# Attention scores from two float32r pieces, two heads side by side in 64-row strips

**Trace summary.** One profiled execution on the slowest core, in us unless ns is written; L12 is line 12 of the kernel. 1 busy time (PEld: TensorE's weight loads), 2 busy tenths in 40 slices (PEclk: granted clock), 3 DMA queues, 4 the chain that ended last, 5 costly groups with the idle time before them and its releaser, 6 DMA issues.

```text
span 801.0 us, 14032 instructions
## 1 busy us (share of the span) xinstructions
PE 784.9 (98%) x4987; PEld 472.6 (59%) x4987; DVE 603.6 (75%) x1641; ACT 409.4 (51%) x862; POOL 336.4 (42%) x347
## 2 busy tenths in 40 slices
PE   8999989999999999999999999999999999999998
PEld 3677545544545566555756655665666646565675
DVE  6868968888998778587796878669586778869413
ACT  4523444756465455446373654646365445646462
POOL 4495056766241169458234227818702013112120
PEclk9999999999999999999999999999999999999999
DMA  8962523433243636242161634424060464210021
GB/s 263 283 179 80 158 69 89 177 76 112 79 148 97 160 112 179 81 134 81 29 194 37 151 99 123 169 70 141 5 201 25 102 153 108 66 42 15 3 79 54
DMA packets 66357, 88.59 MB, mean 111 GB/s; under 512 B 7360, under 2 KB 34880, under 8 KB 66288
## 3 DMA queue, kind: packets, MB, share of 16 engines
q1 hardware_dynamic: 66288, 87.70, 37.5%
HBM read 49.71 MB, written 37.98 MB: 109 GB/s over the span
## 4 chain that ended last, share of the span: by engine, by line
PE 89%; DVE 5%; issue 2%; POOL 1%; ACT 1%; DMA 1%; SPq 0%; DVEq 0%; ACTq 0%; POOLq 0%
PE o_bank L1271 16%; PE banks L1190 14%; PE banks L1253 14%; PE banks L1176 14%; PE banks L1160 13%; PE banks L1134 7%; PE banks L1143 3%; PE banks L1219 3%; PE banks L1257 2%; POOL x_sb L923 1%; DVE part_max L1479 1%; DVE banks L1482 1%; ACT probs L1057 1%; PE banks L1124 1%; DVE row_max L1471 1%
## 5 line engine op out<-in xcount | busy, mean ns | idle before, releaser
L1057 ACT ACTIVATE probs<-banks 128x512 f32<-128x512 f32 (+1 forms) x608 | 309.0, 585 | 289.1 <-PE banks L1257 136.2
L1253 PE MATMUL banks<-q_st,k_st 99*128 99x512 bf16 (+3 forms) x768 | 208.8, 327 | 2.9 <-DVE row_max L1482 0.7
L1190 PE MATMUL banks<-k_st,q_st 96*128 96x512 bf16 (+3 forms) x768 | 208.6, 327 | 1.1 <-DVE row_max L1474 0.4
L1479 DVE TENSOR_REDUCE part_max<-banks 128x1 f32<-128x512 f32 x256 | 159.4, 677 | 6.8 <-PE banks L1190 6.2
L1482 DVE CUSTOM_DVE_ANT_0 banks<-banks,tri,part_max 128x512 f32<-128x512 f32 (+2 forms) x192 | 108.7, 622 | 51.4 <-PE banks L1190 50.9
L1271 PE MATMUL o_bank<-probs,v_sb 128*17 128x512 f32 (+3 forms) x1536 | 133.2, 487 | 0.0
L1160 PE MATMUL banks<-xnT,w_sb 128*128 128x256 f32 x512 | 131.5, 383 | 0.5 <-DVE row_max L1471 0.5
L1482 DVE CUSTOM_DVE_ANT_0 banks<-banks,tri 128x512 f32<-128x512 f32 (+2 forms) x192 | 102.0, 578 | 28.9 <-PE banks L1190 28.8
L1176 PE MATMUL banks<-w_sb,hT 128*128 128x256 f32 x512 | 121.7, 382 | 0.0
L1253 PEld LDWEIGHTS banks<-q_st,k_st 99*128 99x128 bf16 x768 | 70.5, 97 | 73.1 <-ACT probs L1057 16.6
L1190 PEld LDWEIGHTS banks<-k_st,q_st 96*128 96x128 bf16 x768 | 69.0, 98 | 68.8 <-issue 19.5
(11 more groups left out here) (106 smaller groups left out, 788.4 us busy)
## 6 DMA issues: line engine op xcount, KB each, us to landing
term_scratch<-pieces SPq DMA_DIRECT2D x84, 256.0 KB, 3.1
q_st<-term_scratch SPq DMA_DIRECT2D x16, 768.0 KB, 6.0
k_st<-term_scratch SPq DMA_DIRECT2D x16, 768.0 KB, 8.4
y_scratch<-o_norm SPq DMA_DIRECT2D x31, 256.0 KB, 2.4
gates<-gate_scratch SPq DMA_DIRECT2D x24, 256.0 KB, 6.3
acc<-in_x SPq DMA_DIRECT2D x8, 512.0 KB, 3.9
rope_sb<-y_scratch SPq DMA_DIRECT2D x15, 256.0 KB
out<-acc SPq DMA_DIRECT2D x7, 512.0 KB, 2.9
```

The lines of the kernel that those rows point to most:

```text
L1057: nc.scalar.activation(probs[:, h:h + shared(k), PROBS_AT[u]:PROBS_AT[u] + w], bank, ACT.Exp, scale=SCALE).then_inc(s_out, 1)
L1190: last = nc.tensor.matmul(bank[:, d], q_st[0:KROWS, at, h + d, i * P:(i + 1) * P], k_st[0:KROWS, at, h + d, c * HALF:c * HALF + w], start= ...
L1253: last = nc.tensor.matmul(bank[:, i], k_st[0:SROWS, at, h + i, j * P:(j + 1) * P], q_st[0:SROWS, at, h + i, q0:q0 + w], start=(i == 0), st ...
L1479: ins = nc.vector.tensor_reduce(part_max[:, h, at:at + 1], bank[:, 0:w], AX.X, ALU.max)
```

**Timings so far.**

- time, median of 3: 803.04 us (801.26 to 803.17)
- profiled execution, span: 801.0 us
- TensorE (PE) busy: 784.9 us, 98%
- VectorE (DVE) busy: 603.6 us, 75%
- ScalarE (ACT) busy: 409.4 us, 51%
- GpSimd (POOL) busy: 336.4 us, 42%
- TensorE instructions: 4,987 matmuls, 4,987 weight loads

**Computes.**

```python
q, k = rope(q), rope(k)
att = jnp.einsum('bhqd,bhkd->bhqk', q, k) / scale
att = jnp.where(mask, att, -jnp.inf)          # causal
att = jax.nn.softmax(att, axis=-1)
y = jnp.einsum('bhqk,bhkd->bhqd', att, v)
...
h = jax.nn.relu(jnp.einsum('nd,ibd->nib', xf, w1b) + b1b)   # chosen blocks only
y = jnp.einsum('nib,dib->nd', h, w2b) + b2
...
x = x + attention(xn) + ffn(xn)
```

**Change tried.** q and k are split into two pieces instead of three, a high part written as float32r and the float32 remainder, and three products of pieces are kept instead of six: 3 x 16 = 48 rows a head, with two rows for the pieces of the maximum 50. Two heads lie in one stack, at rows 0 and 64, and their matmuls carry a tile position for a strip of 64 rows. The two heads of a strip pair go to two neighbouring banks, (0, 1), (2, 3) or (4, 5), and one instruction of ScalarE (and of VectorE where no mask is needed) reads both; the seventh bank is left to single fills. The mask of every diagonal unit is now added by TensorE, in two 64-row steps; the late mask on VectorE is gone. The split of the maximum moves from five GpSimd instructions to two of VectorE, and two of the five steps of the GpSimd chain that prepares q and k go. The schedule counts a change between strips, columns and full-height matmuls as 230 columns, and feed-forward tiles are cut into four parts.

```diff
-NTERM = 6
-NPIECE = 3
+NTERM = 3
+NPIECE = 2
+STRIP = 64
-Q_PIECE = (0, 1, 2, 0, 1, 0)
-K_PIECE = (0, 0, 0, 1, 1, 2)
+Q_PIECE = (0, 1, 0)
+K_PIECE = (0, 0, 1)
...
+PAIR = 2
+FPARTS = 4
+def parts(w):
+    return 1 if w <= QTR else 2
...
+SWITCH = 230
...
+    def free_pairs():
+        return sum(max(free[at], free[at + 1]) <= clock for at in range(0, BANKS - 1, PAIR))
...
-        q_st = sb("q_st", [P, STACKS, GH, T], BF16)
-        k_st = sb("k_st", [P, STACKS, GH, T], BF16)
+        q_st = sb("q_st", [P, STACKS, PAIR, T], F32R)
+        k_st = sb("k_st", [P, STACKS, PAIR, T], F32R)
...
-CHAIN = ("sin", "cos", "add", "high", "rest", "mid", "low")
+CHAIN = ("sin", "cos", "add", "high", "rest")
...
             def max_unit(n, k, p):     # TensorE
...
+                each = GH // MAX_PARTS[k] // PAIR
+                pair = free_pair("max", n, k, p)
+                for d in range(each):
+                    for s in range(PAIR):
+                        rows = slice(s * STRIP, s * STRIP + KROWS)
+                        last = nc.tensor.matmul(pair[:, s, d * w:(d + 1) * w], q_st[rows, at, p * each + d, i * P:(i + 1) * P],
+                                                k_st[rows, at, p * each + d, c * HALF:c * HALF + w], start=(d == 0),
+                                                stop=(d == each - 1), tile_position=(s * STRIP, 0))
                 last.then_inc(m_fill, 1)
...
             def score(n, k, p):        # TensorE
...
+                mask = diagonal(c, j)
+                for d in range(each):
+                    for s in range(PAIR):
+                        rows = slice(s * STRIP, s * STRIP + SROWS)
+                        last = nc.tensor.matmul(pair[:, s, d * w:(d + 1) * w], k_st[rows, at, p * each + d, j * P:(j + 1) * P],
+                                                q_st[rows, at, p * each + d, q0:q0 + w], start=(d == 0),
+                                                stop=not mask and d == each - 1, tile_position=(s * STRIP, 0))
                 if mask:
...
+                    for step in range(2):
+                        for s in range(PAIR):
+                            rows = slice(s * STRIP, (s + 1) * STRIP)
+                            eye = eye_halves[rows, step, None, :].broadcast_to([STRIP, each, P])
+                            last = nc.tensor.matmul(squares[:, s], tri_halves[rows, step, :], eye, start=False,
+                                                    stop=(step == 1), tile_position=(s * STRIP, 0))
...
             def exp(n, k, p):          # ScalarE
...
+                heads = banks[:, at:at + PAIR, 0:each // PAIR * w].rearrange("p b (c w) -> p c b w", w=w)
+                to = probs[:, p * each:(p + 1) * each, PROBS_AT[u]:PROBS_AT[u] + w]
+                nc.scalar.activation(to.rearrange("p (c b) w -> p c b w", b=PAIR), heads, ACT.Exp, scale=SCALE).then_inc(s_out, 1)
...
             def max_unit(n, k, p):     # VectorE
...
+                if half and c == 0:
+                    nc.vector.tensor_reduce(part_max[:, p * PAIR:(p + 1) * PAIR, at], banks[:, first:first + PAIR, 0:w],
+                                            AX.X, ALU.max).then_inc(m_out, 1)
                     return
+                for d in range(each):
...
+                    ins = nc.vector.tensor_tensor_reduce(bank, bank, tri[:, HALF - w:HALF], 1.0, least, ALU.add, ALU.max, to)
```

More of the change, by code:

```diff
@@ L8 @@
 F32 = mybir.dt.float32
+F32R = mybir.dt.float32r
 BF16 = mybir.dt.bfloat16
@@ L88, in ffn @@
 def ffn(b, *tiles):
-    return [("ffn", b, t, part) for t in tiles for part in range(2)]
+    return [("ffn", b, t, part) for t in tiles for part in range(FPARTS)]
 def proj(b, *halves):
@@ L187, in width, with score_parts, slots @@
     return (c + 1) * HALF - max(c * HALF, j * P)
[L190 to L197, removed]
+def score_parts(k):
+    return parts(width(k))
+def slots(n_parts):
+    return PAIR if n_parts == 1 else 1
 def regions():
@@ L266, in pump, with held @@
             pool_free = max(pool_free, todo[0]) + POOL[todo[1][0]]
[L267 to L270, removed]
+            pooled[todo[1]] = pool_free + GATED
     def engine_of(kind):
         return "scalar" if kind in ON_S or kind == "score" else "vector"
+    def held(engine):
+        return sum(reader[i] == engine and free[i] > clock for i in range(BANKS))
@@ L275, in may_fill, with turn_to @@
+    def free_pairs():
+        return sum(max(free[at], free[at + 1]) <= clock for at in range(0, BANKS - 1, PAIR))
     def may_fill(kind):
-        engine = engine_of(kind)
-        held = sum(reader[i] == engine and free[i] > clock for i in range(BANKS))
-        return min(free) <= clock and held < MOST
+        if kind in ("max", "score"):
+            return free_pairs() and held(engine_of(kind)) + PAIR <= MOST
+        return min(free) <= clock and held(engine_of(kind)) < DENSE_MOST
+    def turn_to(new):
+        nonlocal clock, mode
+        clock += SWITCH if mode != new else 0
+        mode = new
@@ L280, in fill, with take_banks, alone @@
+    def take_banks(what, at, n):
+        before[what] = [user[i] for i in range(at, at + n) if user[i] is not None]
+        bank[what] = at
+        for i in range(at, at + n):
+            user[i], reader[i] = what, engine_of(what[0])
     def fill(what, columns):
         nonlocal clock
-        at = min(range(BANKS), key=lambda i: free[i])
+        turn_to("dense")
+        def alone(i):
+            return i == BANKS - 1 or free[i ^ 1] > clock
+        able = [i for i in range(BANKS) if free[i] <= clock]
+        at = max(able, key=alone) if able else min(range(BANKS), key=lambda i: free[i])
@@ L283, in fill, with fill_pair @@
         clock = max(clock, free[at]) + columns
-        if user[at] is not None:
-            before[what] = user[at]
-        bank[what], user[at], reader[at] = at, what, engine_of(what[0])
-        return at
-    def read(what, at, columns):
+        take_banks(what, at, 1)
+        return at
+    def fill_pair(what, columns):
+        nonlocal clock
+        turn_to("strips")
+        at = min(range(0, BANKS - 1, PAIR), key=lambda i: max(free[i], free[i + 1]))
+        clock = max(clock, free[at], free[at + 1]) + columns
+        take_banks(what, at, PAIR)
+        return at
@@ L290, in read @@
+    def read(what, at, columns, n=1):
         engine = engine_of(what[0])
         ready[engine] = max(ready[engine], clock + LATE) + columns
-        free[at] = ready[engine] + FREED
+        for i in range(at, at + n):
+            free[i] = ready[engine] + FREED
     def do_max():
-        nonlocal maxed, heads, wide
+        nonlocal maxed, heads
         what = maxima[maxed]
-        k = what[2] // GH
+        n, k = what[1:3]
         i, c, w = MAXU[k]
         order.append(what)
-        wide = w > P
@@ L301, in do_max @@
         maxed += 1
[L302 to L313, removed]
-        order.append(what)
[L315 to L322, removed]
+        each = GH // MAX_PARTS[k]
@@ new lines, in do_max, with do_score @@
+        heads += each
+        at = fill_pair(what, w * each // PAIR)
+        read(what, at, 190 + each * 5 * w // 2 if i > 3 and c == 0 else each * (5 * w // 2 + 310), PAIR)
+        if k in (3, NU - 1):
+            to_place[n, k // 4 and 1] = ready["vector"] + GATED
+    def do_score():
+        nonlocal scored
+        what = scores.pop(0)
+        n, k = what[1:3]
+        order.append(what)
+        each = GH // score_parts(k)
+        scored += each
+        columns = each // PAIR * (width(k) + (2 * P if diagonal(*UNITS[k]) else 0))
+        read(what, fill_pair(what, columns), 11 * each * width(k) // 5 + 230, PAIR)
@@ L346, in do_run, with pool_done @@
             chores.append((clock, scored + 8, ("norm", (stop - 1) // NU, 0 if stop % NU else 1)))
+    def pool_done(*what):
+        return pooled.get(what, clock + 1) <= clock
     def work_ready(what):
-        return what[0] != "ffn" or what[1] == 0 or gated.get((what[1], what[2] // 2, FB // 2 - 1), clock + 1) <= clock
+        kind, b = what[0], what[1:2] != () and what[1]
+        if kind == "ffn" and b:
+            t, part = what[2:]
+            return pool_done("gate", b, t // 2, part) and pool_done("bias", b, t // 4)
+        if kind == "proj" and (b or what[2] >= 2) and what[3] == 0:
+            n = 4 * b + what[2] - 2
+            return n < 2 or pool_done("rest", n // 4, n % 4)
+        if kind == "xnT" and b:
+            return pool_done("xn", b, 2 * what[2] + 1)
+        if kind == "chosenT" and b:
+            return founds.get(b, clock + 1) <= clock
+        return True
     def do_work(works):
-        nonlocal clock, wide
+        nonlocal clock
         what = works.pop(0)
@@ L357, in do_work @@
         order.append(what)
-        wide = what[0] != "maxT"
         if what[0] == "ffn":
[L360 to L373, removed]
+            if what[3] == 0:
+                free[fill(what[:3], COST["ffn"])] = float("inf")
+            else:
+                turn_to("dense")
```

(154 more changed lines are left out.)

294 lines of the change are left out of this document (109 added, 185 removed).

**Predicted.** TensorE, busy 785 of 801 us, was taken to bound the kernel: 803 - 112 (pairs) + 12 (mask) + 38 (shape changes) + 10 (waits) = 751, said as 750 us; range 715 to 798, or about 855 if pairs save nothing.

**Outcome.**

| | before | after |
|---|---|---|
| median | 802.85 us (801.26 to 803.17, 4 runs) | 872.14 us (869.01 to 875.16, 4 runs) |
| profiled span | 801.0 us | 868.0 us |
| TensorE busy | 784.9 us | 810.8 us |
| TensorE not busy in the span | 16.1 us | 57.2 us |
| granted TensorE clock, mean | 0.998 | 0.963 |

The account below looks back on a forecast made before the run.

Parts of the forecast that it names:

- 12 us for the mask: Causal mask of every diagonal unit, now done by TensorE in two half-height steps: 28 us instead of 16, so 12 us more.
- A pair of heads takes what one head took: Maxima and scores (q times k): two heads in 64-row strips work side by side, so 224 us become 112.
- 420 changes of shape at 0.09 us: TensorE going between strips and full-height work: 640 pair fills in runs of about three, two changes a run, 38 us.
- 10 us of new waits: Three fixed bank pairs serving both readers, with VectorE loaded over 80% of the new time: 10 us allowed.
- float32r streams like bfloat16: Matmuls of q times k: float32r streams a column as fast as bfloat16, a condition for 224 us becoming 112.
- The other side, 855 us: Pairs of heads save almost nothing, through half-pace float32r or unhidden weight loads (0.28 us a pair): about 855 us; slower, chance 0.18.

**Why the prediction was wrong.**

The forecast was 750 us: 112 us saved by letting two heads share the array, 12 us for the mask, 38 us for changes of shape, 10 us for waits. It came out at 872 us. The saving came; two costs that were sized too small ate it. The larger one by the rows, and so the main cause of the slowdown, is that TensorE pays for each change between 64-row strips and full-height matmuls, 433 times, about 0.1 us on either side: a four-matmul dense block that took 0.87 us takes 1.06 us between strips, and a pair of heads 0.34 instead of 0.24 us behind dense work. At 0.19 us that is 82 us. Waits and the slow clock that goes with them come second, with some 40 us of idle time and up to 30 us of slow clock more than before.

- *A pair of heads takes what one head took.* That held, where pairs follow each other. A pair of 512 columns goes by in 0.24 us, where two heads took 0.44; with the medians for the narrower widths, the pairs alone need 143 instead of 255 us, 112 us less.
- *420 changes of shape at 0.09 us.* The number held (433), the price did not, and this step failed. It was read off two matmuls ahead of a value product, 0.53 us instead of 0.44, so off one side of a change to column tiles. Behind that value product the next start followed in 0.22 us, as elsewhere, so nothing was paid there; between strips and full height the block behind the change pays as much as the block ahead. By the starts on both sides a change costs 0.19 us, and the term is 82 us, not 38.
  Runs in which the number of changes moved give less. With the dense work cut to one strip, TensorE's busy time at full clock fell by 0.13 us for each change that went, but the dense matmuls then ran among the heads. With a 16-column full-height matmul ahead of each pair fill, 827 changes came on top and the kernel took 976 us; with the same small matmul in a strip it took 912. Of the 0.13 us for each change added, 0.09 us is left when that control is taken off. So that a change costs time is shown; the size that these runs give is 0.09 to 0.13 us, and none of them isolates it, while the rows of this kernel show 0.19 us.
  The Trainium skill, "TensorEngine Tiling (Array Packing)", Key Properties, says that a change of tiling mode drains the engine; the trace agrees, with 0.1 us on either side.
- *10 us of new waits.* This step failed too. TensorE was not busy for 57 us instead of 16, and ran 64 us at 1.2 GHz instead of 3. With VectorE's maxima halved the kernel took 859 us, with ScalarE's exponentials halved as well 835: the two readers of the paired banks are worth 37 us, in gaps and slow clock, and neither does it alone. The forecast saw VectorE's load as over 80% of the new time and allowed 10 us for it. A schedule that prices the change at 0.19 us gave back another 22 us (850 us); these two gains were not measured together.
- *12 us for the mask.* It took 18 us more, some of it the change of shape behind it: the four mask matmuls of a 128-column pair take 0.22 us in the median ahead of dense work, and 0.10 ahead of another pair.
- *float32r streams like bfloat16.* Nearly so in wide matmuls only: at full height 512 columns took 0.23 us against 0.22, but 128 columns 0.112 against 0.055. At full height, one head after the other and with an order made for it, the same kernel took 889 us; maxima, scores and dense work there need 59 us more of TensorE's time than with bfloat16. So the strips are not the fault of the new form but its cure: against float32r at full height they gain 17 us, or 39 us with the schedule that knows the price.
- *The other side, 855 us.* The time ended near it, but not by its way: neither slow streaming in the strips nor weight loads are to be seen at 0.24 us a pair.

The terms as measured, -112 for the pairs, +82 for the changes, +18 for the mask (some of it changes), +2 for value products, +40 for idle time, sum to +30 us; the spans differ by 67. The slow clock can fill up to 30 of the other 37: 64 us at half the full clock lose 32 us at most, and before it was 3 us at that level. With 0.09 us a change the sum would be -13 us, and 50 us would stay open even after the clock. What is left was not isolated, and neither was which of the two terms, changes or waits, the forecast had more wrong: 44 us for the changes by the rows, 30 to 60 for waits and clock.

The run with both readers halved says the same another way. TensorE's dense work and transposes took 411 us there by the timeline, 44 more than before the change, and the pairs 208 us, 65 more than the 143 of their own pace. The clock of that run (0.980) can have cost 16 us of it, which leaves 93 us, or 0.2 us for each of 433 changes. Changes into value products are in it too.

Left untested alone are the three fixed pairs of banks in place of seven single ones, and the other rules of the new schedule.

**What to carry to other kernels.**

Price a change of array shape on both sides, from the last start of one shape to the first pace of the next, and multiply it by the number of times that the order alternates. Here two matmuls of 0.22 us side by side gained 0.2 us, and one change cost 0.19. Packing two heads pays where many packed matmuls follow each other; in this kernel, with three bank pairs for two readers, 182 of 247 runs were one to three pairs of heads long. When the matmuls get shorter, the readers of PSUM, at unchanged work, begin to hold a kernel that seemed bound by TensorE alone: halving their work gave 37 of 872 us.

**What the runs showed of the hardware.**

The granted clock was at 0.50 (1.2 GHz) from 40 to 100 us while TensorE was busy for 60.0 of 60 us, in the kernel whose dense matmuls use 64 of the 128 rows; the mean over that run was 0.803. With full-height dense matmuls the kernel had run at 1.00 from 30 to 90 us. The Trainium skill, "TensorE: Matmul & The Clock Gate", Part 1, ties the gate to how busy the engine has been recently; this stretch differs, as a busy share of 100% went with the lower level. Which property of the 64-row work it was, was not tested.

A 16-column matmul in one strip was not hidden by the other strip: two pairs with it between them started 0.35 us apart instead of 0.24.
